# A Perceiver layer on one core: softmax scaling moved to ScalarE, output sum read from PSUM, score row shifted in its banks

## What was changed

ScalarE scales the probabilities behind its exponential, between the copies of two projection units; VectorE keeps the reciprocal. The output sum is formed by a reduction of the lower half of `ps_o` and two additions that read the upper half from PSUM directly, for both heads of the pair at full width; `o_t` becomes twice as wide and is stored by four DMAs instead of one. TensorE waits for the end of this sum (`o_done`) where it waited for the reductions (`o_halves`). The score row begins at column 222 of its four banks, so that its pieces are 290, 512, 512 and 288 wide instead of 512, 512, 512 and 66.

```diff
-        SC = [(c * BANK, min(BANK, LC2 - c * BANK)) for c in range(4)]
+        S0 = (4 * BANK - LC2) // 2 // 2 * 2
+        SC = [(max(c * BANK, S0), min((c + 1) * BANK, S0 + LC2)) for c in range(4)]
...
+            def store_o(b):
+
+                for s in range(2):
+                    for e in range(2):
+                        row = 2 * HD * s + HD * e
+                        to = attn_t.rearrange("(g p) n -> p g n", p=P)[row:row + HD, :, bass.ds(b * LQ, LQ)]
+                        sp.dma_start(to, o_t[row:row + HD, :, LQ * e:LQ * e + LQ]).then_inc(o_stored, 16)
...
-                for part in range(2):
-                    nc.vector.tensor_reduce(o_sum[:, part, :], ps_o[64 * part:64 * part + 64, 0:2].rearrange("p h c -> p c h"),
-                                            AX.X, ALU.add).then_inc(o_halves, 1)
-                dve.wait_ge(o_halves, (n + 1) * 2)
-                for e in range(2):
-                    own = slice(HD * e, HD * e + HD)
-                    ins = nc.vector.scalar_tensor_tensor(
-                        out=o_t[64 * s + HD * e:64 * s + HD * e + HD, g, :], in0=o_sum[own, 0, LQ * e:LQ * e + LQ],
-                        scalar=bv_sb[own, p:p + 1], in1=o_sum[own, 1, LQ * e:LQ * e + LQ], op0=ALU.add, op1=ALU.add)
-                ins.then_inc(o_done, 1)
+                nc.vector.tensor_reduce(o_low[:], ps_o[64:128, 0:2].rearrange("p h c -> p c h"), AX.X, ALU.add
+                                        ).then_inc(o_low_done, 1)
+                dve.wait_ge(o_low_done, n + 1)
+                nc.vector.scalar_tensor_tensor(out=o_mid[:], in0=ps_o[0:64, 0], scalar=bv_sb[:, p:p + 1], in1=o_low[:],
+                                               op0=ALU.add, op1=ALU.add).then_inc(o_mid_done, 1)
+                dve.wait_ge(o_mid_done, n + 1)
+                nc.vector.tensor_tensor(o_t[64 * s:64 * s + 64, g, :], ps_o[0:64, 1], o_mid[:], ALU.add).then_inc(o_done, 1)
...
-            def normalise(n, p):
+            def invert(n, p):
                 q = p % 2
                 dve.wait_ge(exp_done, n + 1)
                 nc.vector.reciprocal(row_inv[:, q:q + 1], row_sum[:, q:q + 1]).then_inc(inv_done, 1)
-                dve.wait_ge(inv_done, n + 1)
-                nc.vector.tensor_scalar(probs[q], probs[q], row_inv[:, q:q + 1], None, ALU.mult
-                                        ).then_inc(probs_done, 1)
...
+            def normalise(n, p):
+                q = p % 2
+                act.wait_ge(inv_done, n + 1)
+                nc.scalar.activation(probs[q], probs[q], ACT.Copy, scale=row_inv[:, q:q + 1]).then_inc(probs_done, 1)
...
-                        for u in (AT[p][g] if g < 2 else AT[p][2] + AT[p][3] if g == NG - 1 else []) if kv else []:
+                        for u in (AT[p][g] if g < 2 else AT[p][2] if g == NG - 1 else []) if kv else []:
+                            copy_unit(b + 1, 1 - par, u)
+                        if g == NG - 1 and later(b, par, p, 1):
+                            normalise(n + 1, (p + 1) % PAIRS)
+                        for u in AT[p][3] if kv and g == NG - 1 else []:
                             copy_unit(b + 1, 1 - par, u)
...
-                    pe.wait_ge(o_halves, 2 * n)
+                    pe.wait_ge(o_done, n)
```

More of the change, by code:

```diff
@@ L152, in cross_attention @@
         row_inv = sb("row_inv", [P, 2])
-        o_sum = sb("o_sum", [2 * HD, 2, P])
-        o_t = sb("o_t", [P, DT, LQ])
+        o_low = sb("o_low", [2 * HD, P])
+        o_mid = sb("o_mid", [2 * HD, P])
+        o_t = sb("o_t", [P, DT, P])
         zeros = sb("zeros", [P, ZERO_W])
@@ L196, in cross_attention @@
         pt_done, pt_hi_done, pt_lo_done = sem("pt_done"), sem("pt_hi_done"), sem("pt_lo_done")
-        pv_done, o_halves, o_done, o_stored = sem("pv_done"), sem("o_halves"), sem("o_done"), sem("o_stored")
+        pv_done, o_low_done, o_mid_done = sem("pv_done"), sem("o_low_done"), sem("o_mid_done")
+        o_done, o_stored = sem("o_done"), sem("o_stored")
         rows_zeroed, tail_zeroed = sem("rows_zeroed"), sem("tail_zeroed")
@@ L284, in batch @@
                         sp.wait_ge(o_done, PAIRS * b)
-                        sp.dma_start(attn_t.rearrange("(g p) n -> p g n", p=P)[:, :, bass.ds((b - 1) * LQ, LQ)],
-                                     o_t[:]).then_inc(o_stored, 16)
+                        store_o(b - 1)
                     if kv:
@@ L329, in _ @@
             sp.wait_ge(o_done, PAIRS * B)
-            sp.dma_start(attn_t.rearrange("(g p) n -> p g n", p=P)[:, :, (B - 1) * LQ:], o_t[:]).then_inc(o_stored, 16)
-            sp.wait_ge(o_stored, 16 * B)
+            store_o(B - 1)
+            sp.wait_ge(o_stored, 64 * B)
             sp.wait_ge(rows_zeroed, 16 * pieces * (B - 1))
@@ L440, in guard @@
                 dve.wait_ge(scores_done, n + 1)
-                nc.vector.tensor_reduce(row_max[:, q:q + 1], ps_s[:, 0:LC], AX.X, ALU.max).then_inc(max_done, 1)
+                nc.vector.tensor_reduce(row_max[:, q:q + 1], ps_s[:, S0:S0 + LC], AX.X, ALU.max).then_inc(max_done, 1)
                 dve.wait_ge(max_done, n + 1)
@@ L466, in batch @@
                     if p == 1 and positive(b):
-                        dve.wait_ge(o_stored, 16 * b)
+                        dve.wait_ge(o_stored, 64 * b)
                     if positive(n):
@@ L481, in batch @@
                     if one_on:
-                        normalise(n + 1, one_on[2])
+                        invert(n + 1, one_on[2])
                     if two_on and p == PAIRS - 2:
@@ L533, in _ @@
             split_k(0, 0, 1)
-            normalise(0, 0)
+            invert(0, 0)
             over_batches(dve, batch)
@@ L570, in exponent @@
                     act.wait_ge(pt_done, (n - 1) * NG)
-                nc.scalar.activation(probs[q], ps_s[:, 0:LC], ACT.Exp, bias=neg_max[:, q:q + 1], scale=SCALE,
+                nc.scalar.activation(probs[q], ps_s[:, S0:S0 + LC], ACT.Exp, bias=neg_max[:, q:q + 1], scale=SCALE,
                                      accum_out=row_sum[:, q:q + 1]).then_inc(exp_done, 1)
+            def normalise(n, p):
+                q = p % 2
+                act.wait_ge(inv_done, n + 1)
+                nc.scalar.activation(probs[q], probs[q], ACT.Copy, scale=row_inv[:, q:q + 1]).then_inc(probs_done, 1)
             def round_v(b, par, p):
@@ L617, in _ @@
             exponent(0, 0)
+            normalise(0, 0)
             over_batches(act, batch)
@@ L658, in scores @@
                 for part in range(2):
-                    for c0, w in SC:
-                        last = nc.tensor.matmul(ps_s[:, c0:c0 + w], q_blocks[half][:, p % 4, part, :],
-                                                k_parts[:, c0:c0 + w], start=(part == 0), stop=(part == 1))
+                    for c0, c1 in SC:
+                        last = nc.tensor.matmul(ps_s[:, c0:c1], q_blocks[half][:, p % 4, part, :],
+                                                k_parts[:, c0 - S0:c1 - S0], start=(part == 0), stop=(part == 1))
                 last.then_inc(scores_done, 1)
```

## The program it belongs to

```python
# x: (16, 64, 512)   ctx: (16, 1601, 512)   16 heads of 32
q, kv = layernorm(x) @ Wq + bq, ctx @ Wkv + bkv
scores = einsum('bhid,bhjd->bhij', q, k) * 32 ** -0.5
attn = softmax(scores, axis=-1)
out = einsum('bhij,bhjd->bhid', attn, v)
x = x + out @ Wout + bout
x = x + linear_attention(layernorm(x))
x = x + experts(layernorm(x))      # 8 experts, two per token
```

## Where the time went without the edit

| | before |
|---|---|
| device time, median of three | 2648.12 us |
| span of the profiled execution | 2643.8 us |
| TensorE matmul busy | 2413.4 us (91%) |
| VectorE busy | 1749.9 us (66%) |
| ScalarE busy | 1099.2 us (42%) |
| GpSimd busy | 1081.5 us (41%) |

### Profiler output for the unedited kernel

The page is one execution under the profiler, slowest core; times in us unless marked ns, Lnnn a source line. Parts: engine busy times, 40 slices in busy tenths (PEclk is TensorE's granted clock), DMA queues, the critical chain, the costliest instruction groups (busy, mean ns, idle before and its releaser), DMA issues. The chain is left out here.

```text
span 2643.8 us, 41258 instructions
## 1 busy us (share of the span) xinstructions
PE 2413.4 (91%) x14596; PEld 2125.1 (80%) x14596; DVE 1749.9 (66%) x2316; ACT 1099.2 (42%) x1878; POOL 1081.5 (41%) x436
## 2 busy tenths in 40 slices
PE   8899999999999999999999999998579928999994
PEld 6688888888888888888888888886438628999993
DVE  3177777777778787777777777778764425554552
ACT  3244444444444454444444444444322214444440
POOL 2155555555455554545545555554320021111113
PEclk9999999999999999999999999999889959999997
DMA  4211111111111111111111111113030033443433
GB/s 149 90 29 45 37 45 41 54 43 38 38 49 43 35 57 37 38 52 33 53 45 37 39 46 54 39 42 102 8 142 1 1 123 136 148 157 141 167 123 119
DMA packets 114016, 176.91 MB, mean 67 GB/s; under 512 B 51856, under 2 KB 71568, under 8 KB 113808
## 3 DMA queue, kind: packets, MB, share of 16 engines
q1 hardware_dynamic: 108048, 159.51, 19.2%
q0 software_dynamic: 2560, 8.39, 1.0%
q10 hardware_dynamic: 3200, 6.29, 0.6%
HBM read 137.19 MB, written 36.96 MB: 66 GB/s over the span
## 5 line engine op out<-in xcount | busy, mean ns | idle before, releaser
L356 POOL TENSOR_TENSOR k_parts<-k_t,k_parts 64x1602 fp32r<-64x1602 f32 x128 | 426.0, 3328 | 458.1 <-DVE k_parts L418 458.0
L646 PE MATMUL ps_kv<-ctx_hi,wk_hi 128*128 128x256 f32 (+1 forms) x1536 | 464.0, 302 | 13.0 <-POOL ctx_lo L345 13.0
L646 PE MATMUL ps_kv<-ctx_lo,wk_hi 128*128 128x256 f32 (+1 forms) x1536 | 441.1, 287 | 0.0
L646 PE MATMUL ps_kv<-ctx_hi,wk_lo 128*128 128x256 f32 (+1 forms) x1536 | 440.6, 287 | 0.0
L370 POOL TENSOR_TENSOR v_parts<-v,v_parts 128x832 fp32r<-128x832 f32 x128 | 281.4, 2199 | 381.1 <-ACT v_parts L581 379.9
L451 DVE TENSOR_SCALAR probs_both<-probs_both,row_inv 128x1601 f32<-128x1601 f32 x128 | 407.4, 3183 | 4.5
L646 PE MATMUL ps_kv<-wv_hi,ctx_hi 128*128 128x512 f32 (+1 forms) x832 | 340.1, 409 | 0.0
L646 PE MATMUL ps_kv<-wv_hi,ctx_lo 128*128 128x512 f32 (+1 forms) x832 | 327.8, 394 | 0.0
L646 PE MATMUL ps_kv<-wv_lo,ctx_hi 128*128 128x512 f32 (+1 forms) x832 | 326.7, 393 | 0.0
L551 ACT ACTIVATE k_t<-ps_kv,bk_sb 128x256 f32<-128x256 f32 (+1 forms) x384 | 185.8, 484 | 306.3 <-PE ps_kv L646 301.7
L458 DVE TENSOR_TENSOR probs_t<-ps_pt,probs_t 128x512 fp32r<-128x512 f32 x368 | 205.9, 559 | 153.7 <-ACT probs_t L563 150.4
(11 more groups left out here) (215 smaller groups left out, 4219.2 us busy)
## 6 DMA issues: line engine op xcount, KB each, us to landing
w_raw<-w_dram SPq DMA_DIRECT2D x96, 512.0 KB, 4.8
ctx_raw<-ctx_dram SPq DMA_DIRECT2D x81, 512.0 KB, 3.6
rows_in<-zeros SPq DMA_DIRECT2D x90, 128.0 KB, 2.0
ctx_raw<-ctx_dram SPq DMA_DIRECT2D x16, 644.0 KB, 4.2
q_blocks<-q_parts SPq DMA_DIRECT2D x256, 32.0 KB, 1.8
rows_out<-zeros SPq DMA_DIRECT2D x1, 6144.0 KB, 21.2
rows<-rows_in SPq DMA_DIRECT2D x8, 768.0 KB, 5.7
rows_out<-down ACTq DMA_DIRECT2D x8, 768.0 KB, 3.6
```

The lines of the kernel that those rows point to most:

```text
L356: nc.gpsimd.tensor_tensor(k_parts[64 - 64 * s:128 - 64 * s, :], k_t[par][64 * s:64 * s + 64, g, :], k_parts[64 * s:64 * s + 64, :].bitcast ...
L646: last = nc.tensor.matmul(o, still, moving, start=(k == 0 and i == 0), stop=(k == DT - 1 and i == 2))
```

## A guess before measuring

TensorE was taken to bound the 15 filled batches, the chain from scores to turn the last. Gains of 33, 7 and 11 us sum to 51 us, so 2597 us, between 2570 and 2620 us in 8 of 10 cases.

## Timing with the edit

The kernel now needs 1.7% less time.

The kernel after takes 2603.07 us (median of four runs, 2599.95 to 2604.43) against 2646.02 us before in the same comparison: a ratio of 0.9832, 95% interval 0.9818 to 0.9846. It is 43 us faster. The profiled execution spans 2598.2 us, against 2643.8 us before.

A forecast was written before the change was run, and what follows sets the result against it.

The forecast's parts named there:

- The wait for the scaling in the filled batches: Filled batches: the weight loads' 35.2 us wait for the scaling in 1500 us goes, saving 30 us, 33 over all.
- The 0.1 us a time: Filled batches: about 0.1 us taken off the gain per removed wait, as such a gap costs that anyhow.
- The last batch: Last batch: the turn waits 3.11 us for the scaling, which comes about 1.6 us earlier in seven pairs, 11 us.
- The rests and the output sum: Filled batches: perhaps a third of the 21.0 us wait for rests goes, 7 us, as VectorE starts sum and rests earlier.
- The other half of the step: Output sum: it lies off the path once it starts early, and waiting for its end costs nothing.
- The way to the other side: ScalarE frees `ps_kv` late; TensorE waits 0.6 us in 120 pairs, 72 us, giving 2669 us; slower by over 0.2%: 0.04.
- The shift of the score row: Score pieces: they have the same columns, so the shift brings nothing.

## Afterwards

### Why the prediction was right, and where it was not

The prediction was 2597 us in 2570 to 2620 us and the kernel took 2603.07 us. The forecast gain of 51 us was 43 us measured. That the sum came so near is in part luck, since two terms were missed that have opposite signs and nearly the same size: the output sum brought 20 to 25 us instead of 7, and the returns of the batch loop took 12.6 us back.

**The main cause.** VectorE's scaling of the probabilities stood in TensorE's way because it waited for GpSimd's key pass (the low parts of the keys): 112 of 128 scalings ended 0.85 us behind that pass and took 3.1 to 4.0 us, the other 16 took 1.05 us. With only VectorE's order changed, so that the pass starts behind the scaling, 127 of 128 took 1.05 us. On ScalarE the scaling takes 1.65 us and was never held. The wait of the weight loads for it, 35.2 us from 200 to 1700 us, is gone, and with the scaling alone moved a batch without a loop return takes 109.7 us instead of 111.8 and the kernel 2626.76 us. The second cause is the output sum: its two small additions read SBUF twice and were held up to 5.02 us by GpSimd once a batch; reading PSUM they take 0.34 and 0.28 us. With everything but the scaling changed, a batch takes 110.1 us and the kernel 2628.60 us. With both it takes 108.4 us. The scaling alone brought 22.1 us, the rest alone 20.3 us, both together 43 us.

**The wait for the scaling in the filled batches** was put at 33 us, 2.2 us a batch. Measured with the scaling alone moved: 2.1 us in a batch without a loop return. Right there; in a batch with a return that kernel was 2.9 us slower than the kernel before (see the return of the loop below). The 0.1 us a time that the sum took off, as the cost of such a gap in any case, was shown by no row and no run has it apart.

**The last batch** was put at 11 us, 1.6 us in each of seven pairs, from the difference of 3.27 us and ScalarE's 1.61 us. Measured: 86.4 to 74.2 us, 12.2 us. Right in size, but its condition was unseen. With a spare scaling left on VectorE, on which nothing depends, the last batch took 88.4 us: the second group of probabilities to be transposed goes to `ps_o` and there waits up to 2.60 us a pair, 12.3 us in all, for the output sum. VectorE must be free too.

**The rests and the output sum.** TensorE also waited for the rests (the low parts of the transposed groups, which VectorE forms), 21.0 us from 200 to 1700 us. A third of it, 7 us, was to go because the scaling no longer stood ahead of the output sum and the rests on VectorE. This step failed. Of the 21.0 us, 17.4 are thirteen waits of 1.34 us, one at the end of every batch, and they had nothing to do with the scaling: with the scaling alone moved they stayed whole, the additions of the output sum still taking 5.01 us. It went with the additions' operand in PSUM, and was worth 1.3 us (both parts against the scaling alone, 109.7 to 108.4) to 1.7 us (without the scaling, 111.8 to 110.1) a batch, 20 to 25 us in fifteen batches. The row of the 3.27 us scaling already told that VectorE waits for GpSimd; I didn't ask which other VectorE instructions the same passes hold. The other half of the step, that waiting for the end of the output sum costs nothing once it starts early, held: in the kernel after no weight load waits for it from 200 to 1700 us, and in the last batch 0.7 us in all. Where VectorE is held it does cost: 2.9 us in the last batch with the scaling left on VectorE, 12.3 us with the spare one.

**The return of the loop** was not in the sum. At each of the six returns ScalarE stays idle for 4.2 to 4.6 us instead of 2.2 to 2.4, TensorE waits about 2.1 us for the rest (the low part of a transposed group) behind it, and a batch with a return costs 3.4 us more than one without, where it was 1.3 us: 6 x 2.1 = 12.6 us given back. It goes with ScalarE's program: the five kernels with the scaling in it show it, the three without don't, and the one with the scaling alone shows 5.6 to 6.6 us. Delaying the stores behind it changed nothing (4.1 to 4.7 us, batches of 111.7 against 111.8 us). Why the longer program idles longer stays open.

**The way to the other side**, that ScalarE would free `ps_kv` late, did not come: from 200 to 1700 us no matmul waits for these copies, and TensorE is busy for 98.8% of the time from 1000 to 1700 us. **The shift of the score row** was put at nothing; with the row back at the bank start the kernel took 2600.87 us.

The books: 15 batches at 3.4 us are 51 us, less 12.6 us at the returns is 38.4 us, and the first batch had 1.3 us more; 39.6 us were measured. With 12.2 us of the last batch that is 51.8 us from the first exponential to the last. The span shows 45.6 us: the 6 us between lie in the stages behind, where kernels with the same code differ by as much (742.9 to 749.5 us), and stay open.

### What to carry to other kernels

When an elementwise VectorE instruction over SBUF takes several times what the same form takes elsewhere in the trace, look at where it ends, not how long it is: if it ends a fixed time behind a GpSimd pass, it was waiting. Then list every VectorE instruction of that form that can meet those passes, since an order that spares one can hand the wait to the next (1.0% slower here). Two things took it away here: the same work on ScalarE, 1.63 to 1.65 us every time, and an operand read from PSUM, 0.34 and 0.28 us inside the pass. When you free VectorE of one held instruction, look again: with the scaling gone, the additions behind it were held in every pair. And read the seams of a loop by themselves: about 2 us at each return took back a quarter of what the batches had gained.

### What the runs showed of the hardware

- Two additions of 32x64 on VectorE took 0.57 us, or up to 5.02 us where two GpSimd passes followed each other over them; with one operand in PSUM they took 0.34 and 0.28 us for four times the elements each, in the middle of a pass.
- The same scaling of 128x1601 takes 1.05 us on VectorE when it is not held and 1.65 us on ScalarE, and the slower engine gave the faster kernel.
- At the jump back over two batches ScalarE idles 2.2 to 2.7 us in three kernels and 4.1 to 4.9 us in four others that differ in its program by one instruction a pair.
- In the kernel with the scaling alone that idle time was 5.6 to 6.6 us. Transfers took 0.5 to 0.6 of the DMA engines' time in that gap, in the kernel after 0.3 to 0.5, and in the kernel with delayed stores nothing but instruction transfers ran there. Since the last two have the same idle time (4.2 to 4.6 and 4.1 to 4.7 us), transfers at that share didn't lengthen it; whether those of the kernel with the scaling alone did was not tried.
